# Joint units of attention and feed-forward in the second layer of a two-layer kernel

## The chip, the cores and the metric

One core of one Trainium2 chip runs the whole program in one launch. The metric is the device time of one execution in microseconds; the median of three runs is compared, and one further execution was profiled.

## What is computed

Two layers on x of shape 2 x 1024 x 128, each with an attention-like block and a feed-forward block, and a layer norm after every residual sum. Layer 0 (time mixing with a scan, then a routed mixture of experts) is not touched here. Layer 1 is self-attention with 16 heads of 8 channels, in which query and key are the same projection and a hash mask is added to the scores, and then eight dense experts whose outputs are summed:

```python
scores = einsum('bhqd,bhkd->bhqk', qkh, qkh) / sqrt(DH) + mask   # 2 batches, 16 heads, 1024 x 1024
ctx = softmax(scores) @ v
x = layernorm(x + ctx)
for wg, wu, wd in experts:                                       # 8 experts, 128 -> 512 -> 128
    acc += (silu(x @ wg) * (x @ wu)) @ wd
x = layernorm(x + acc)
```

## The kernel before

Every engine has its own program, written out by hand, and semaphores order them. In layer 1 all of attention runs first, then all of the feed.

**Attention** (`attend`, from line 1676). The 16 heads of a batch stand in four groups of four; with two batches that is eight groups G, numbers 4 to 7 being batch 1. A group is 16 units: two halves of 512 queries, and in each half eight tiles kt of 128 keys. One unit on TensorE is four score matmuls (`scores`, line 1855: 32 rows by 128 columns of the array, one per head, each into a bank of its own) and four value matmuls (`values`, line 1881: 128 rows by 32 columns, in two passes as their operands are f32), the values two units behind the scores. ScalarE takes exp of two heads at a time (line 1743, 128 x 1024), so two exponentials per unit. PSUM has eight banks of 512 columns: six for scores (three pairs), two for the values of the two halves. Beside the units TensorE turns what the next group needs: q and k sides (`turn`, line 1483, four transposes each) and the outputs of a half (`turn_out`, line 1839); VectorE takes these out of PSUM (lines 1475, 1479, 1766, 1755 and 1758). Once per group VectorE splits the weights of one expert into an f16 high part and an f16 low part (`split`, lines 1770 and 1772); SP's queue fetches each expert's weights when the split two before it is done. Between the two batches lies a branch (`rescue`) that is not taken with these inputs.

**Feed** (`feed`, from line 1956). Four chunks c of 512 tokens, in each 8 experts times 4 slices of 128 hidden columns: 32 steps a chunk, 128 in all, numbered n. A step on TensorE is three matmuls into a gate bank and three into an up bank (line 2217; the products of high and low parts), and three adds (line 2203) of step n - 3 into the chunk's sum bank. ScalarE takes Silu of the gate (line 2119) and later rounds the product to f16 (`high`, line 2113). VectorE multiplies (line 2157) and forms the low part (line 2150). Gate and up have two banks each, used in turn. Before a chunk, x is normed on VectorE, turned on TensorE (line 2069) and split into high and low; after it the sums are turned (line 2189), normed and stored.

Of the kernel before, what the change touches and what calls it, by code (L numbers as in the profile page):

```python
# [1430 lines left out]
def sides(nc, g, ctx):  # L1431
# [40 lines left out]

    def take_q(dve, G, half, ps):
        dve.wait_ge(q_turned, 2 * G + half + 1)
        nc.vector.tensor_copy(qT[:, G % 2, half * CH:(half + 1) * CH], ps).then_inc(qT_ready, 1)
# [23 lines left out]
    stage.clear, stage.prepare, stage.take_q, stage.take_k = clear, prepare, take_q, take_k  # L1499
# [175 lines left out]
def attend(nc, g, a, m, ctx, pj, pr, rescued, following):  # L1675
# [18 lines left out]
    EXB = 4  # L1694

# [6 lines left out]
    slot = lambda n: pb[:, 2 * (n % SLOTS):2 * (n % SLOTS) + 2, :]  # L1702
    pv_bank = lambda half: pb[:, 6 + half, :]

# [5 lines left out]
    o_ready = sem("at_o_ready")  # L1710
# [23 lines left out]

    def scalar(act):
        for u in range(B * UPB):
            G, half, kt = of_unit(u)
            for pair in range(PAIRS):
                n = u * PAIRS + pair
                act.wait_ge(s_ready, 2 * (n + 1))  # L1740
                if pair == 0 and u >= EXB:
                    act.wait_ge(pv_done, u - EXB + 1)
                nc.scalar.activation(ex[:, u % EXB, 2 * pair:2 * pair + 2, :], slot(n), ACT.Exp).then_inc(exp_done, 1)  # L1743
            if u == 1:
                pj.take_x(act, 2, pv_bank(1))
            if u == 7:
                pj.take_x(act, 3, pv_bank(1))
            if G == NG - 1 and half == 0 and kt == 5:
                following.take_x(act, 0, pv_bank(1))
# [12 lines left out]

    def vector(dve):
        def take_pv(G, half):
            dve.wait_ge(pv_done, G * UPG + (half + 1) * GT)
            nc.vector.tensor_copy(oT[:, half * CH:(half + 1) * CH], pv_bank(half)).then_inc(oT_ready, 1)

        def split(e):
            dve.wait_ge(raw1_in[e % 2], (e // 2 + 1) * 48)
            nc.vector.tensor_scalar(g.w1h[:, e, :], raw1[:, e % 2, :], W_SCALE, None, ALU.mult).then_inc(high_ready, 1)  # L1770
            dve.wait_ge(high_ready, e + 1)
            nc.vector.scalar_tensor_tensor(out=g.w1l[:, e, :], in0=raw1[:, e % 2, :], scalar=W_SCALE, in1=g.w1h[:, e, :],  # L1772
                                           op0=ALU.mult, op1=ALU.subtract).then_inc(raw1_used, 1)

# [6 lines left out]
        def first_half(G):  # L1781
            if G == 0:
                pj.stats(dve, 3)
                pj.norm(dve, 3)
                pj.take_qkv(dve, 2, 0, pv_bank(1))
                pj.take_qkv(dve, 2, 1, pv_bank(1))
            elif G != HG:
                take_pv(G - 1, 1)
                take_out(dve, G - 1, 1, pv_bank(1))
# [9 lines left out]
            if G < NG - 1:  # L1799
                pr.prepare(dve, G + 1)  # L1800
            else:
                following.norm_in_stats(dve, 0)
                following.norm_in(dve, 0)
            split(G)

        def second_half(G):
            take_pv(G, 0)
            take_out(dve, G, 0, pv_bank(0))
            if G < NG - 1:
                take_sides(G + 1)  # L1810
            else:
                following.norm_in_stats(dve, 1)
                following.low_x(dve, 0)
# [5 lines left out]
            if G == 2:  # L1819
                pj.bits_first(dve, 1)  # L1820
                pj.bits_last(dve, 1)

        for G in range(NG):
            first_half(G)
            second_half(G)
            if G == HG - 1:
                take_pv(G, 1)
                take_out(dve, G, 1, pv_bank(1))
                rescued.vector(dve)
        take_pv(NG - 1, 1)  # L1830

    def last_out(dve):
        take_out(dve, NG - 1, 1, pv_bank(1))

    def turn_out(pe, G, half):
        pe.wait_ge(oT_ready, HALVES * G + half + 1)
        for i in range(TPC):
            t = half * TPC + i
            last = nc.tensor.transpose(pv_bank(half)[:, i * P:(i + 1) * P], oT[:, t * P:(t + 1) * P], g.ident[:, :])  # L1839
        last.then_inc(o_turned, 1)  # L1840

    def tensor(pe):
        def scores(u):
            G, half, kt = of_unit(u)
            if kt == 0:
                pe.wait_ge(qT_ready, HALVES * G + half + 1)
            if half == 0 and kt % TPC == 0:
                pe.wait_ge(kT_ready, HALVES * G + kt // TPC + 1)
            if u >= 1:
                pe.wait_ge(exp_done, u * PAIRS - 1)  # L1850
            for pair in range(PAIRS):
                for i in range(2):
                    h = 2 * pair + i
                    part = slice(h * AUG, (h + 1) * AUG)
                    nc.tensor.matmul(slot(u * PAIRS + pair)[:, i, :], kT[part, G % 2, kt * P:(kt + 1) * P],  # L1855
                                     qT[part, G % 2, half * CH:(half + 1) * CH], start=True, stop=True).then_inc(s_ready, 1)

        def bank_free(G, half):
# [11 lines left out]
            if half == 1 and HG <= G < NG - 1:  # L1870
                pe.wait_ge(o_ready, HALVES * G)
            if half == 1 and G == NG - 1:
                pe.wait_ge(following.xh_ready, 1)

        def values(u):
# [4 lines left out]
            for h in range(HPG):  # L1880
                last = nc.tensor.matmul(pv_bank(half)[h * AUG:(h + 1) * AUG, :], va[:, G % 2, kt, h, :], ex[:, u % EXB, h, :],  # L1881
                                        start=(kt == 0), stop=(kt == GT - 1))
            last.then_inc(pv_done, 1)

        def aside(u):
            G, half, kt = of_unit(u)
            if half == 0 and kt == 3 and G not in (0, HG):
                turn_out(pe, G - 1, 1)
# [24 lines left out]
            if G == NG - 1 and half == 0 and kt == 5:  # L1913
                pe.wait_ge(o_ready, HALVES * G)
                following.turn_x(pe, 0, pv_bank(1))
            if half == 1 and kt == 3:
                turn_out(pe, G, 0)
            if half == 1 and G < NG - 1:
# [13 lines left out]
        for b in range(B):  # L1932
            for u in range(b * UPB, (b + 1) * UPB):
                scores(u)
                if u >= b * UPB + LAG:
                    values(u - LAG)
                aside(u)
            for u in range((b + 1) * UPB - LAG, (b + 1) * UPB):
                values(u)
            if b == 0:  # L1940
                turn_out(pe, HG - 1, 1)
                rescued.tensor(pe)

    def turn_last(pe):
        turn_out(pe, NG - 1, 1)
    stage.sync = sync
    stage.gpsimd = gpsimd
    stage.scalar = scalar
    stage.last_out = last_out
    stage.turn_last = turn_last  # L1950
    stage.vector = vector
    stage.tensor = tensor
    return stage

def feed(nc, g, a, m, ctx):
# [10 lines left out]
    LAG = 3  # L1967
    STEPS = E * HC
    silu, h32, hh, hl, sums = m.silu, m.h32, m.hh, m.hl, m.sums
# [8 lines left out]
    pb = g.pb  # L1978
    gate_ps = lambda k: pb[:, 2 * (k % 2), :]
    up_ps = lambda k: pb[:, 2 * (k % 2) + 1, :]  # L1980
    sum_ps = lambda c: pb[:, 4 + c % 2, :]
# [7 lines left out]
    xT_ready = sem("fd_xT_ready")  # L1989
# [4 lines left out]
    silu_ready = sem("fd_silu_ready")  # L1994
    h_ready = sem("fd_h_ready")
# [5 lines left out]
    sums_turned = sem("fd_sums_turned")  # L2001
    out_vare_ready = sem("fd_out_vare_ready")
# [5 lines left out]
    def whole(eng, step, beside):  # L2008

        for c in range(NC):  # L2010
# [24 lines left out]
    def norm_stats(link, mv, of):  # L2035
        for i in range(TPC):
            last = nc.vector.bn_stats(stats[:, i, :], of[:, i * C:(i + 1) * C])  # L2037
        link(last)
        for i in range(TPC):
            last = nc.vector.bn_aggr(mv[:, i, :], stats[:, i, :])  # L2040
        link(last)

    def norm_in_stats(dve, c):
        link = chain(dve, dve_step, steps)
        b, t0, rows = c // CPB, (c % CPB) * TPC, slice(c * TPC, (c + 1) * TPC)
        zc = z[:, c % 2, :]
        link(nc.vector.tensor_tensor(  # L2047
            zc.rearrange("p (t g n) -> p t g n", t=TPC, g=HG),
            g.x0[:, rows, :].rearrange("p t (g n) -> p t g n", g=HG),
            g.ctx[:, b * HG:(b + 1) * HG, t0:t0 + TPC, :, :].rearrange("p g t h d -> p t g (h d)"), ALU.add))  # L2050
        norm_stats(link, mv_in, zc)
        nc.vector.tensor_scalar(vare[:, 0, :], mv_in[:, :, 1], LN_EPS, None, ALU.add).then_inc(in_vare_ready, 1)
# [8 lines left out]
    def low_x(dve, c):  # L2061
        dve.wait_ge(xh_ready, c + 1)
        nc.vector.tensor_tensor(g.xl[:, c * CH:(c + 1) * CH], xT[:, :], g.xh[:, c * CH:(c + 1) * CH],
                                ALU.subtract).then_inc(xl_ready, 1)
# [14 lines left out]
    def gpsimd(pool):  # L2079
# [15 lines left out]
        for c in range(NC):  # L2095
            if c >= 1:
                rsqrt_out(c - 1)
            if c < NC - 2:
                rsqrt_in(c + 2)
        rsqrt_out(NC - 1)  # L2100

    def scalar(act):
        def take_sums(c):
            act.wait_ge(summed, c + 1)
            if c >= 1:
                act.wait_ge(sums_turned, c)
            nc.scalar.activation(sums[:, :], sum_ps(c), ACT.Copy, scale=1.0 / W_SCALE).then_inc(sums_ready, 1)

        def high(n, k):

            act.wait_ge(h_ready, n + 1)
            wait(act, added, n - LAG)
            nc.scalar.activation(hh[:, k, :], h32[:, k % 2, :], ACT.Copy).then_inc(hh_ready, 1)  # L2113

# [308 lines left out]
```

## Time and profile before

| | us |
|---|---|
| median of 3 runs (847.97 to 853.43) | 851.15 |
| the profiled execution, its own time | 853.61 |
| its span, from first to last instruction | 852.1 |
| busy in it: TensorE / ScalarE / VectorE | 761.5 / 608.9 / 532.5 |
| attention of batch 0, first to last exponential | 329.6 to 456.1 |
| attention of batch 1 | 462.7 to 588.7 |
| feed, steps 0 to 63 (chunks 0 and 1) | 588.9 to 714.5 |

A row of a timeline gives the start in us from the span's start, the duration in us, the engine (PE is TensorE's matmuls, PEld its weight loads, ACT ScalarE, DVE VectorE), the line, and how many equal instructions were merged into the row (x4). Matmuls are pipelined and their ends are modelled; the distance from one start to the next tells what one costs. Idle time before an instruction and what ended it stand in brackets.

### The profile page before, as it was taken

To read this page: it belongs to the slowest core of one execution; us is meant where nothing else is said; L and a number is where in the kernel's file an instruction comes from. 1 tells how busy PE (TensorE), PEld (TensorE's weight loads), DVE (VectorE), ACT (ScalarE), POOL (GpSimd) and SP (SyncE) were. 2 spreads that over 40 slices of the span, in tenths; PEclk is the share of its full clock that TensorE was granted. 3 is DMA by queue.
4 is the path that set the end of the run, shared out by engine and by line. 5 is a ranking of instruction groups with operands and counts; after the bars stand their busy time and mean duration, and the time that the engine had idled before them with its cause. 6 is when DMAs were issued, how large, how long until landed. Compare 5 with 4: busy or idle time off the path is not lost.

```text
span 852.1 us, 15264 instructions
## 1 busy us (share of the span) xinstructions
PE 761.5 (89%) x5339; PEld 387.5 (45%) x5339; DVE 532.5 (62%) x1147; ACT 608.9 (71%) x957; POOL 65.1 (8%) x79
## 2 busy tenths in 40 slices
PE   5687868999999988998986889889999999999996
PEld 2365655777776664222222222223444444444442
DVE  3777876777888874444454032334767777776775
ACT  5644436788988866999996999998565565565553
POOL 2432320100001000000000000000000000000000
PEclk9878987999999998999998999999999999999998
DMA  7100000000000002101110110000000000000000
GB/s 236 52 1 1 0 8 1 2 2 2 2 2 2 2 1 75 38 1 38 38 38 3 38 37 2 2 1 1 0 1 1 0 13 1 0 13 1 0 13 13
DMA packets 18107, 14.49 MB, mean 17 GB/s; under 512 B 1093, under 2 KB 14840, under 8 KB 18040
## 3 DMA queue, kind: packets, MB, share of 16 engines
q1 hardware_dynamic: 18040, 13.60, 5.3%
q8 instruction: 42, 0.69, 0.3%
q14 instruction: 25, 0.20, 0.1%
HBM read 12.55 MB, written 1.05 MB: 16 GB/s over the span
## 4 chain that ended last, share of the span: by engine, by line
PE 37%; ACT 14%; issue 8%; DVE 3%; POOL 0%; POOLq 0%; DVEq 0%; ACTq 0%
PE pb L2217 16%; ACT ex_scores L1743 13%; PE pb L2203 7%; PE pb L1881 6%; PE pb L1855 4%; PE pb L1483 2%; PE pb L1839 1%; PE pb L1374 1%; DVE fd_stats L2037 0%; PE pb L2069 0%; DVE fd_hl L2150 0%; DVE moe L2047 0%; ACT ex_scores L2119 0%; DVE w1l L1772 0%; DVE ex_scores L2157 0%
## 5 line engine op out<-in xcount | busy, mean ns | idle before, releaser
L1743 ACT ACTIVATE ex_scores<-pb 128x1024 f32<-128x1024 f32 x256 | 239.2, 1060 | 21.0 <-PE pb L1855 18.9
L2119 ACT ACTIVATE ex_scores<-pb 128x512 f32<-128x512 f32 x128 | 76.5, 597 | 101.5 <-PE pb L2217 101.5
L1881 PE MATMUL pb<-ex_scores,va 128*32 128x512 f32 x1024 | 139.3, 618 | 0.4 <-ACT ex_scores L1743 0.4
L2157 DVE SCALAR_TENSOR_TENSOR ex_scores<-pb,ex_scores 128x512 f32<-128x512 f32 x128 | 88.5, 691 | 70.6 <-PE pb L2217 54.9
L949 ACT ACTIVATE h<-pb,cols 128x512 f32<-128x512 f32 x128 | 89.7, 701 | 36.0 <-issue 17.3
L967 DVE TENSOR_TENSOR hl<-h,hh 128x512 f16<-128x512 f32 x128 | 87.5, 706 | 31.4 <-ACT hh L950 30.4
L2217 PE MATMUL pb<-xh,w1h 128*128 128x512 f16 x256 | 97.0, 379 | 0.7 <-DVE ex_scores L2157 0.7
L2217 PE MATMUL pb<-xl,w1h 128*128 128x512 f16 x256 | 97.0, 379 | 0.0
L2217 PE MATMUL pb<-xh,w1l 128*128 128x512 f16 x256 | 97.0, 379 | 0.0
L924 PE MATMUL pb<-w0h,hh 128*128 128x128 f16 x512 | 91.2, 224 | 2.3 <-DVE hl L967 2.2
L1855 PE MATMUL pb<-qT,kT 32*128 32x512 f32 x512 | 66.8, 511 | 29.3 <-ACT ex_scores L1743 21.5
L924 PE MATMUL pb<-w0l,hh 128*128 128x128 f16 x512 | 91.2, 224 | 0.0
L924 PE MATMUL pb<-w0h,hl 128*128 128x128 f16 x512 | 91.2, 224 | 0.0
L950 ACT ACTIVATE hh<-pb,cols 128x512 f16<-128x512 f32 x128 | 90.2, 705 | 0.0
L2150 DVE TENSOR_TENSOR fd_hl<-ex_scores,fd_hh 128x512 f16<-128x512 f32 x128 | 87.2, 681 | 0.1
L2113 ACT ACTIVATE fd_hh<-ex_scores 128x512 f16<-128x512 f32 x128 | 79.6, 622 | 2.1 <-DVE ex_scores L2157 2.1
L1855 PEld LDWEIGHTS pb<-qT,kT 32*128 32x128 f32 x512 | 25.5, 187 | 107.8 <-ACT ex_scores L1743 83.5
L924 PEld LDWEIGHTS pb<-w0h,hh 128*128 128x128 f16 x512 | 51.4, 100 | 5.5 <-DVE hl L967 2.7
L924 PEld LDWEIGHTS pb<-w0l,hh 128*128 128x128 f16 x512 | 51.5, 101 | 3.0
L924 PEld LDWEIGHTS pb<-w0h,hl 128*128 128x128 f16 x512 | 51.5, 101 | 0.0
L911 PE MATMUL pb<-xh,w0h 128*128 128x512 f16 x128 | 49.2, 385 | 0.3 <-issue 0.3
L911 PE MATMUL pb<-xl,w0h 128*128 128x512 f16 x128 | 49.3, 385 | 0.0
(266 smaller groups left out, 1081.9 us busy)
## 6 DMA issues: line engine op xcount, KB each, us to landing
raw<-in_L_ffn_w_dram SPq DMA_DIRECT2D x16, 256.0 KB, 6.1
at_raw<-in_L_ffn_Wg_dram SPq DMA_DIRECT2D x8, 256.0 KB, 2.7
at_raw<-in_L_ffn_Wu_dram SPq DMA_DIRECT2D x8, 256.0 KB, 3.0
at_raw<-in_L_ffn_Wd_dram SPq DMA_DIRECT2D x8, 256.0 KB, 3.8
x<-in_L_attn_x_dram SPq DMA_DIRECT2D x4, 256.0 KB, 3.3
out_dram<-moe SPq DMA_DIRECT2D x4, 256.0 KB, 2.3
w_v<-in_L_attn_W_value_dram SPq DMA_DIRECT2D x1, 256.0 KB, 3.9
w_k<-in_L_attn_W_key_dram SPq DMA_DIRECT2D x1, 256.0 KB, 4.0
```

What stands on the lines that cost most here:

```text
L911: last = nc.tensor.matmul(hid_bank(k), lhs[:, e, w], rhs[:, x], start=(i == 0), stop=(i == 2))
L924: last = nc.tensor.matmul(out_bank(q)[:, tok], lhs[:, q % 2, k, tok], rhs[:, e, w2], start=(k == 0 and j == 0), stop=(k == HC - 1 and j == 2))
L949: nc.scalar.activation(h32[:, k, :], hid_bank(k), ACT.Relu, scale=1.0 / W_SCALE, bias=b1)
L950: nc.scalar.activation(hh[:, q % 2, k, :], hid_bank(k), ACT.Relu, scale=1.0 / W_SCALE, bias=b1).then_inc(hh_ready, 1)
L967: nc.vector.tensor_tensor(hl[:, q % 2, k, :], h32[:, k, :], hh[:, q % 2, k, :], ALU.subtract).then_inc(hl_ready, 1)
L1743: nc.scalar.activation(ex[:, u % EXB, 2 * pair:2 * pair + 2, :], slot(n), ACT.Exp).then_inc(exp_done, 1)
L1855: nc.tensor.matmul(slot(u * PAIRS + pair)[:, i, :], kT[part, G % 2, kt * P:(kt + 1) * P], qT[part, G % 2, half * CH:(half + 1) * CH], star ...
L1881: last = nc.tensor.matmul(pv_bank(half)[h * AUG:(h + 1) * AUG, :], va[:, G % 2, kt, h, :], ex[:, u % EXB, h, :], start=(kt == 0), stop=(kt ...
L2113: nc.scalar.activation(hh[:, k, :], h32[:, k % 2, :], ACT.Copy).then_inc(hh_ready, 1)
L2150: nc.vector.tensor_tensor(hl[:, k, :], h32[:, k % 2, :], hh[:, k, :], ALU.subtract).then_inc(hl_ready, 1)
L2157: nc.vector.scalar_tensor_tensor(out=h32[:, k % 2, :], in0=up_ps(k), scalar=1.0 / W_SCALE, in1=silu[:, k % 2, :], op0=ALU.mult, op1=ALU.mu ...
L2217: last = nc.tensor.matmul(ps, lhs[:, bass.ds(e, 1), w], rhs[:, x], start=(i == 0), stop=(i == 2))
```

## The change

Batch 0's attention stays as it is. Batch 1's attention is run jointly with feed steps 0 to 60 in 64 joint units w: unit w has attention unit w of batch 1 and, from w = 3 on, feed step n = w - 3. Steps 61 to 63 follow by themselves, and chunks 2 and 3 as before.

- PSUM in the joint part: two score pairs (four banks), one bank for values (both halves), one gate bank, one up bank, one sum bank. Every turn beside the units (outputs, q and k sides, x, sums) goes through the gate bank; TensorE waits first until VectorE has read the gate, and the next gate waits until VectorE has taken the turned block.
- Scores: the two matmuls of a pair wait for the exponential that frees that pair's banks; the first pair stands before the values, the second after them. Values come one unit behind.
- Silu is made from tanh: ScalarE takes tanh(g/2), VectorE forms (tanh + 1) * g and then multiplies with up and 1/2. So VectorE has one instruction of 128 x 512 more per step.
- The taking of turned x, its rounding and its low part are on VectorE in the joint part. `prepare` of the next group is cut into five parts in five units.
- The splits of experts 0 to 6 lie in batch 0 (two per group), that of expert 7 ahead of the joint units.

```diff
 at.scalar / at.vector / at.tensor (batch 0):
-            if G < NG - 1:
-                pr.prepare(dve, G + 1)
-            else:
-                following.norm_in_stats(dve, 0)
-                following.norm_in(dve, 0)
-            split(G)
+            pr.prepare(dve, G + 1)
+            split(dve, 2 * G)
...
+            if 2 * G + 1 < E - 1:
+                split(dve, 2 * G + 1)
...
+    def joint_scalar(act):
+        for w in range(UPB):
+            n = w - BEGIN - 1
+            exponential(act, UPB + w, 0)
+            if n >= 0:
+                following.tanh_of(act, n, n % HC, gate_ps)
...
+            exponential(act, UPB + w, 1)
+            if n >= 1:
+                following.high(act, n - 1, (n - 1) % HC)
...
+    def joint_vector(dve):
+        following.norm_in_stats(dve, 0)
+        following.norm_in(dve, 0)
+        following.copy_x(dve, 0, side_ps)
+        following.high_x(dve, 0)
+        following.low_x(dve, 0)
+        split(dve, E - 1)
+        for w in range(UPB):
+            n = w - BEGIN - 1
+            G, at = HG + w // UPG, w % UPG
+            if n >= 0:
+                following.gated_product(dve, n, n % HC, gate_ps, up_ps)
+            if at == 0 and w > 0:
+                take_pv(dve, G - 1, 1, joint_pv)
+            if at == 1 and w > 1:
+                take_out(dve, G - 1, 1, side_ps)
+            if at == GT:
+                take_pv(dve, G, 0, joint_pv)
+            if at == GT + 1:
+                take_out(dve, G, 0, side_ps)
+            if G < NG - 1 and at in (11, 12):
+                pr.take_q(dve, G + 1, at - 11, side_ps)
+            if G < NG - 1 and at in (13, 14):
+                pr.take_k(dve, G + 1, at - 13, side_ps)
...
+            if n >= 1:
+                following.low(dve, n - 1, (n - 1) % HC)
...
+    def joint_tensor(pe):
+        def next_scores(u, pair):
+            if u == UPB:
+                pe.wait_ge(exp_done, UPB * PAIRS)
+            else:
+                pe.wait_ge(exp_done, u * PAIRS + pair - 1)
+            scores(pe, u, pair)
...
+        for w in range(UPB):
+            n = w - BEGIN
+            G, at = HG + w // UPG, w % UPG
+            if w < UPB - 1:
+                next_scores(UPB + w + 1, 0)
+            if w >= 1:
+                joint_values(UPB + w - 1)
+            if at == 1 and w > 1:
+                side_free(n - 1)
+                turn_out(pe, G - 1, 1, side_ps)
...
+            if w < UPB - 1:
+                next_scores(UPB + w + 1, 1)
+            if n >= following.LAG:
+                following.joint_add(pe, n - following.LAG)
...
+            if at == 1 and w > 1:
+                pe.wait_ge(o_ready, HALVES * G)
...
+            if n >= 1:
+                pe.wait_ge(following.gated, n)
+            following.gate(pe, n, gate_ps)
+            if n >= 1:
+                pe.wait_ge(following.h_ready, n)
+            following.up(pe, n, up_ps)
+        joint_values(B * UPB - 1)
...
+    def gated_product(dve, n, k, gate_ps, up_ps):
+        dve.wait_ge(silu_ready, n + 1)
+        nc.vector.scalar_tensor_tensor(out=silu[:, k % 2, :], in0=silu[:, k % 2, :], scalar=1.0, in1=gate_ps,
+                                       op0=ALU.add, op1=ALU.mult).then_inc(gated, 1)
+        dve.wait_ge(up_ready, n + 1)
+        dve.wait_ge(gated, n + 1)
+        wait(dve, hl_ready, n - 1)
+        nc.vector.scalar_tensor_tensor(out=h32[:, k % 2, :], in0=up_ps, scalar=0.5 / W_SCALE ** 2, in1=silu[:, k % 2, :],
+                                       op0=ALU.mult, op1=ALU.mult).then_inc(h_ready, 1)
```

## Rows read from the trace of the kernel before

**Rows 1.** The page's first line.

```profile
span 852.1 us, 15264 instructions
```

**Rows 2.** Windows: batch 1's attention, two chunks of feed; busy of PE, PEld, DVE, ACT, POOL.

```profile
463.50:587.70 124.20, 108.50 (x840) 31.37 (x837) 39.98 (x98) 120.35 (x131) 2.41 (x2) 0.95 0.05 14
588.90:714.50 125.60, 124.92 (x587) 57.43 (x586) 91.78 (x172) 73.58 (x133) 3.03 (x3) 1.00 0.01 3
```

**Rows 3.** The exponentials' line in batch 1: count, min/median/max ns, first and last start.

```profile
L1743 ACT ACTIVATE ex_scores<-pb x128: 1017/1044/1203, 463.6 to 586.5; 128x1024 f32<-128x1024 f32 x128
```

**Rows 4.** Timeline of attention units of batch 1, TensorE.

```profile
482.37 0.50 PE L1855 MATMUL pb<-qT,kT 32*128 32x512 f32 x4 [0.34 <-ACT ex_scores L1743]
...
484.21 0.50 PE L1855 MATMUL pb<-qT,kT 32*128 32x512 f32 x4 [0.34 <-ACT ex_scores L1743]
```

**Rows 5.** Timeline of batch 0, where TensorE runs without a wait.

```profile
402.15 0.66 PE L1839 MATMUL pb<-ident,x 128*128 128x128 f32 x4
402.73 0.19 PEld L1855 LDWEIGHTS pb<-qT,kT 32*128 32x128 f32 x4 [0.17 <-issue]
402.74 0.51 PE L1855 MATMUL pb<-qT,kT 32*128 32x512 f32 x4
...
403.18 1.06 PE L1881 MATMUL pb<-ex_scores,va 128*32 128x512 f32 x8
```

**Rows 6.** Timeline of a feed step: gate, activation, next gate.

```profile
640.30 0.38 PE L2217 MATMUL pb<-xh,w1h 128*128 128x512 f16 x1
...
641.15 0.60 ACT L2119 ACTIVATE ex_scores<-pb 128x512 f32<-128x512 f32 x1 [0.83 <-PE pb L2217]
...
642.24 0.38 PE L2217 MATMUL pb<-xh,w1h 128*128 128x512 f16 x1
```

**Rows 7.** Timeline of TensorE: attention to feed, a turn between steps, step 64.

```profile
587.70 1.06 PE L1881 MATMUL pb<-ex_scores,va 128*32 128x512 f32 x8 [0.39 <-ACT ex_scores L1743]
588.70 0.39 PE L2186 MATMUL pb<-xh,fd_eye 128*128 128x512 f16 x1
...
594.75 0.60 PE L1839 MATMUL pb<-ident,x 128*128 128x128 f32 x4
595.18 0.38 PE L2217 MATMUL pb<-xh,w1h 128*128 128x512 f16 x1
...
714.48 0.38 PE L2217 MATMUL pb<-xh,w1h 128*128 128x512 f16 x1
```

**Rows 8.** Timeline of TensorE at the start of batch 1.

```profile
462.73 0.80 PE L1855 MATMUL pb<-qT,kT 32*128 32x512 f32 x4 [3.77 <-issue]
...
471.56 0.50 PE L1855 MATMUL pb<-qT,kT 32*128 32x512 f32 x4
```

**Rows 9.** Window between the batches; the number before DMA share is the granted clock.

```profile
461.00:471.30 10.30, 6.33 (x32) 1.60 (x32) 5.16 (x14) 7.08 (x8) 0.00 (x0) 0.50 0.21 65
```

**Rows 10.** The page's groups of the feed on ScalarE and VectorE.

```profile
L2157 DVE SCALAR_TENSOR_TENSOR ex_scores<-pb,ex_scores 128x512 f32<-128x512 f32 x128 | 88.5, 691 | 70.6 <-PE pb L2217 54.9
...
L2150 DVE TENSOR_TENSOR fd_hl<-ex_scores,fd_hh 128x512 f16<-128x512 f32 x128 | 87.2, 681 | 0.1
L2113 ACT ACTIVATE fd_hh<-ex_scores 128x512 f16<-128x512 f32 x128 | 79.6, 622 | 2.1 <-DVE ex_scores L2157 2.1
```

**Rows 11.** Groups of ScalarE by shape: tanh in layer 0, the table load.

```profile
L303 ACT ACTIVATE ex<-pb 128x512 f32<-128x512 f32 x4 | 2.4, 592 | 4.0 <-PE pb L541 4.0
...
L2119 ACT ACT_TABLE_LOAD x1 | 1.3, 1283 | 0.0
```

**Rows 12.** Groups of VectorE by shape in attention: the weight split.

```profile
L1772 DVE SCALAR_TENSOR_TENSOR w1l<-at_raw,w1h 128x1536 f16<-128x1536 f32 x8 | 14.1, 1758 | 0.3
...
L1770 DVE TENSOR_SCALAR w1h<-at_raw 128x1536 f16<-128x1536 f32 x8 | 7.6, 954 | 0.0
```

**Rows 13.** Timeline of VectorE at the end of batch 0's third group.

```profile
430.04 0.69 DVE L1766 COPY x<-pb 128x512 f32<-128x512 f32 x1
432.91 0.26 DVE L1755 RECIPROCAL at_rden<-pb 128x16 f32<-128x16 f32 x1 [2.18 <-PE pb L1839]
```

More of the change, by code:

```diff
@@ L1733, in gpsimd, with exponential @@
         pj.hash_root(pool, 1)
+    def exponential(act, u, pair):
+        n = u * PAIRS + pair
+        act.wait_ge(s_ready, 2 * (n + 1))
+        if pair == 0 and u == UPB:
+            act.wait_ge(pv_done, UPB)
+        elif pair == 0 and u < UPB and u >= EXB:
+            act.wait_ge(pv_done, u - EXB + 1)
+        elif pair == 0 and u >= UPB + JOINT_EXB:
+            act.wait_ge(pv_done, u - JOINT_EXB + 1)
+        nc.scalar.activation(ex_of(u)[:, 2 * pair:2 * pair + 2, :], slot(n), ACT.Exp).then_inc(exp_done, 1)
     def scalar(act):
-        for u in range(B * UPB):
-            G, half, kt = of_unit(u)
+        for u in range(UPB):
             for pair in range(PAIRS):
[L1739 to L1743, printed above, removed]
+                exponential(act, u, pair)
             if u == 1:
@@ L1869, in bank_free, with early_values @@
                 pe.wait_ge(pj.n1_ready, 2)
[L1870 to L1875, printed above, removed]
+        def early_values(u):
             G, half, kt = of_unit(u)
@@ L1879, in values @@
                 bank_free(G, half)
[L1880 to L1883, printed above, removed]
+            values(pe, u, pv_bank(half))
         def aside(u):
             G, half, kt = of_unit(u)
-            if half == 0 and kt == 3 and G not in (0, HG):
-                turn_out(pe, G - 1, 1)
+            if half == 0 and kt == 3 and G != 0:
+                turn_out(pe, G - 1, 1, pv_bank(1))
             if G == 0 and half == 0:
@@ L1930, in aside @@
                     pr.turn_k(pe, G + 1, 1, pv_bank(0))
[L1932 to L1942, printed above, removed]
+        for u in range(UPB):
+            both_scores(u)
+            if u >= LAG:
+                early_values(u - LAG)
+            aside(u)
@@ L2008, in whole @@
     def whole(eng, step, beside):
-        for c in range(NC):
+        for c in range(FIRST_WHOLE, NC):
             for k in range(HC):
@@ L2094, in gpsimd @@
         rsqrt_in(1)
[L2095 to L2113, printed above, removed]
+        rsqrt_out(0)
@@ new lines, in gpsimd, with take_sums, silu_of @@
+        rsqrt_in(2)
+        rsqrt_in(3)
+        for c in range(1, NC):
+            rsqrt_out(c)
+    def take_sums(act, c):
+        act.wait_ge(summed, c + 1)
+        if c >= 1:
+            act.wait_ge(sums_turned, c)
+        nc.scalar.activation(sums[:, :], sum_ps(c), ACT.Copy, scale=1.0 / W_SCALE).then_inc(sums_ready, 1)
+    def silu_of(act, n, k, ps):
+        act.wait_ge(gate_ready, n + 1)
+        wait(act, h_ready, n - 1)
+        nc.scalar.activation(silu[:, k % 2, :], ps, ACT.Silu, scale=1.0 / W_SCALE).then_inc(silu_ready, 1)
@@ L2159, in step @@
-            if not (isinstance(n, int) and n == 0):
-                low(n - 1, (k - 1) % HC)
-        def beside(c, part):
-            if part == 0 and c == 0:
-                before.last_out(dve)
-            if part == 0 and c < NC - 1:
+            product(dve, n, k, up_ps(k))
+            low(dve, n - 1, (k - 1) % HC)
+        def beside(c, part):
+            if part == 0 and c == FIRST_WHOLE:
+                norm_in_stats(dve, c + 1)
+            if part == 1:
+                stats_out(dve, c - 1)
+                spread_out(dve, c - 1)
+            if part == 1 and c < NC - 1:
@@ new lines, in vector, with half_products @@
+        low(dve, NC * STEPS - 1, HC - 1)
+        stats_out(dve, NC - 1)
+        spread_out(dve, NC - 1)
+        norm_out(dve, NC - 1)
+    def half_products(pe, c, e, k, ps, lo, done):
+        x = slice(c * CH, (c + 1) * CH)
+        w = slice(lo + k * P, lo + (k + 1) * P)
+        for i, (lhs, rhs) in enumerate(((g.w1h, g.xh), (g.w1h, g.xl), (g.w1l, g.xh))):
+            last = nc.tensor.matmul(ps, lhs[:, bass.ds(e, 1), w], rhs[:, x], start=(i == 0), stop=(i == 2))
+        last.then_inc(done, 1)
@@ new lines, in turn_sums, with gate, up @@
+    def turn_sums(pe, c, ps):
+        pe.wait_ge(sums_ready, c + 1)
+        for i in range(TPC):
+            last = nc.tensor.transpose(ps[:, i * P:(i + 1) * P], sums[:, i * P:(i + 1) * P], g.ident[:, :])
+        last.then_inc(sums_turned, 1)
+    def gate(pe, n, ps):
+        if n % STEPS == 0:
+            pe.wait_ge(xl_ready, n // STEPS + 1)
+        half_products(pe, n // STEPS, n % STEPS // HC, n % HC, ps, 0, gate_ready)
+    def up(pe, n, ps):
+        half_products(pe, n // STEPS, n % STEPS // HC, n % HC, ps, H, up_ready)
@@ L2213, in step @@
[L2213 to L2218 removed]
+            pe.wait_ge(silu_ready, n - 1)
+            pe.wait_ge(h_ready, n - 1)
@@ L2247, in feed @@
+        end(pe, NC - 1)
+        turn_sums(pe, NC - 1, sum_ps(NC - 1))
     stage.sync = sync
```

492 lines of the change are left out of this document (329 added, 163 removed).

## The prediction

> **What bounds the kernel now.** I read the windows by stage first, then the exponentials' line, then two timelines of TensorE. The page's span [rows 1] is 852.1 us, the execution's own time 853.61, so 1.5 lie around the span; the median of the runs is 851.15. The change touches the stretch from the first scores of batch 1 (462.73 [rows 8]) to the end of feed step 63, the last step of the first two chunks; step 64 starts at 714.48 [rows 7]. That is 251.75 us. In the windows [rows 2] it is two stages with different limits: attention of batch 1, where ScalarE is busy 120.35 of 124.20, and 64 feed steps, where TensorE is busy 124.92 of 125.60. The idea to be priced is to overlap them, so the reader is to see how much each engine really has free. ScalarE: 128 exponentials of 1.04 [rows 3], of which an attention unit has two. TensorE in such a unit [rows 4]: scores start at 482.37, the next at 484.21, 1.84 us later. In it scores cost 0.44 up to the start of the values (402.74 to 403.18 [rows 5]) and values 1.00 up to what follows them without a wait (587.70 to 588.70 [rows 7]), together 1.44, so TensorE is free for only 0.4. A feed step [rows 6] is 1.94 us (640.30 to 642.24): nine matmuls of 512 columns, one every 0.215, with no gap.
>
> **The joint unit.** 61 of the 64 units of batch 1 take one feed step in. On TensorE a unit is, in its order: scores of one pair, values of the unit before, scores of the other pair, three adds, three gate, three up.
> - Values: 1.00, as now.
> - Feed: 9 matmuls, 1.94, as now. Entering it from another layout is in the 1.00 of the values, which an f16 matmul follows there; I take scores to end no differently.
> - Scores: the four matmuls now go out together and take 0.44 to the start of what follows. The trace never shows a pair alone. Bounds: 0.22, if the price goes by the number of matmuls; 0.44, if it goes by the stream. Four of 512 columns are done in 0.51 [rows 5], where four of the feed's one after another would need 4 x 0.215 = 0.86 before the last one's tail; so they run side by side, each on its 32 rows, and two will last as long as four. I take 0.44 each, 0.88 a unit. The Trainium skill says the same of a span ("TensorE: Matmul & The Clock Gate", Measured speedup vs the span model: the duration of one matmul plus some 4 ns for each further tile, and four such tiles sped up 3.07 times); by that a pair would be 0.43, and splitting gives half the packing away.
> - One more change of layout, from up (128x128) to scores (32x128): the nearest is transposes to scores, 402.15 to 402.74 [rows 5]: 0.59 for four transposes, where the same four between feed matmuls lengthen a step from 1.94 to 2.38 only, by 0.43 (594.75 to 595.18 [rows 7]). So 0.16 go to two switches there. Bounds 0 and 0.16; I take 0.09, a little over one switch. The Trainium skill names a cause ("TensorEngine Tiling (Array Packing)", Key Properties: a change of tiling mode drains the engine). The new unit changes layout four times, an attention unit now twice, a feed step never.
>
> Sum: 0.88 + 1.00 + 1.94 + 0.09 = 3.91 us. One attention unit and one step apart are 1.84 + 1.94 = 3.78. So the overlap recovers 0.4 and the split and the extra switch cost 0.44 + 0.09.
>
> **Is something slower than TensorE in that unit?** ScalarE has two exponentials, a tanh (0.592 on the same shape [rows 11]) and the rounding to f16 (0.622 [rows 10]): 2 x 1.04 + 0.59 + 0.62 = 3.3. Layer 0 already alternates Tanh and Exp, and the only table load after the kernel's first instructions is the one ahead of the first Silu [rows 11]; so alternation costs nothing. VectorE has two products (0.69 each) and the low part (0.68): 2.06 [rows 10]. The longest loop runs through one gate bank: the last gate matmul starts 0.43 after the first, the activation 0.42 later (two pitches after 640.30 is 640.73; 641.15 [rows 6]), tanh 0.6, exponential of the second pair 1.04, some 0.1 of signalling, then on TensorE scores 0.44 and adds 0.65 to the next gate: 3.7. It fits below 3.91, but by 0.2 only. The two new waits on TensorE (gate waits for the first product of the step before, up for the second) come at 0.42 + 0.43 + 0.6 + 0.7 + 0.1 = 2.25 and about 3.0 after the gate's start, against 3.91 and 4.55 at which they are asked: no stall, and adds and scores queued behind them are not late. Values one unit behind instead of two wait for the exponential before the last one, done long before.
>
> **Side work.** Turns of q, k, output, x and sums (four transposes each) were mostly covered, as TensorE had idle time in attention; in a TensorE-bound unit each adds its 0.59 [rows 5]. There are 22 after the first gate (7 outputs, 12 sides, two x, one sums): 22 x 0.59 = 13.0. The gate must wait until VectorE has taken the turned block, a copy of 0.69 [rows 13], behind which stand scores 0.44 and adds 0.65: covered by 0.2 to 0.3; without that cover each would cost up to 0.7, 15 us in all.
>
> **Start and end.** The first gate follows the scores of unit 4 and the values of unit 2. Those scores start now at 471.56 [rows 8], and until about there the granted clock is 0.50 [rows 9], the lower level of 1.2 GHz, after TensorE stood idle between the batches. Add 0.44, values 1.00, the second pair 0.44, the turn of x 0.59, and 1 for pairs sent singly at the low clock (an estimate): 475.0, or 12.3 after 462.73. I take it that VectorE's norm, copy and low part of x are ready by then; each microsecond that they lack comes on top. The last weight split (0.95 + 1.76 [rows 12]) then delays the first product by about 1 us, which the up of step 0 and the scores after it cover. From gate 0 to gate 60: 60 x 3.91 = 234.6, less two units without adds (-1.3), plus begin and end of sums (3 x 0.2). Then gate and up of step 60, the last values and a switch: 2.4. Steps 61 to 63 with the last turn: 3 x 1.94 + 0.43 = 6.3. Sum: 12.3 + 234.6 + 13.0 - 0.7 + 2.4 + 6.3 = 267.9, against 251.75: **+16.1**.
>
> **Batch 0.** Seven of the eight splits now lie there, a second one of 2.7 in the latter half of each of three groups. Behind it on VectorE stands the taking of the values (now 430.04 [rows 13]), on which a turn of TensorE waits. VectorE idles 2.18 before the reciprocal that follows; so of 2.7 at most 1 is late, in the third group, where bits are computed first. ScalarE's exponentials have a unit in hand. 0 to 1.2; I take 0.5. Fetching the weights earlier costs nothing: on SP's queue each fetch waits, as now, for the split two before it, and only the four output stores stand behind. What follows step 64 is the same work.
>
> Sum: +16.6, that is 868.7 for the span and 870.2 for an execution like the profiled one, which lay 2.5 above the median; from the median, 868.
>
> **Rivals.**
> 1. *A pair costs half.* If score matmuls are paid by number, a unit is 3.91 - 0.44 = 3.47, and 60 units save 26: 868 - 26 = 842, faster. Place: the two score groups. For it: nothing shows a pair alone. Against: four run in 0.51 [rows 5]. It decides below 3.49 a unit (25 us off the sum). 10%.
> 2. *Part of the loads and switches is hidden*, as denser work lets weights be loaded ahead. The scores' load is 0.19 and stands at the scores' start, not before (402.73 and 402.74 [rows 5]). Hidden in both pairs it would save about 0.1 each: 3.71, or 868 - 12 = 856, within 1% of no change. Any unit of 3.49 to 3.77 gives that. The Trainium skill has a rule for it ("TensorE: Matmul & The Clock Gate", Step-by-step: what each phase is for): the queue pulls weight loads ahead of matmuls in flight if the row groups do not conflict. The row speaks against it across a change of layout. 18%.
> 3. *The loop through the one gate bank, or the taking of turned blocks, sets the pace*: the covers above are 0.2 each. At 4.11 a unit: +12, 880. For it: tanh, exponential, scores and gate lie in one loop. 12%.
>
> **How the numbers follow.** Forecast (TensorE-bound, 3.80 to 4.00 a unit, 861 to 873) 60%, predicted 868. The range takes in rival 3 and most of rival 2: 853 to 881. About 1% (8.5 us) is what can be told from no change: faster 0.10, same 0.18, slower 0.72.
>
> **What would show it.** In the stretch of the joint units TensorE is busy above 95% at a granted clock of 1.00 (2.4 GHz), the gates' starts lie 3.9 apart (4.5 with a turn), ScalarE idles 0.6 a unit ahead of tanh. A pair of scores followed by values 0.44 after its start confirms the main term; 0.22 refutes it. TensorE idle before gate or scores, released by ScalarE or VectorE, would be rival 3. Step 64 near 731 instead of 714.48 with an unchanged rest would confirm the whole; a shift at the first scores of batch 1 would put it on batch 0. Wrong would be the forecast if units come out below 3.77.

## The result, and the profile after

| | before | after |
|---|---|---|
| median, us (4 runs each) | 850.15 (847.97 to 853.43) | 864.67 (862.34 to 867.88) |
| ratio | | 1.017, 95% interval 1.0122 to 1.0218 |
| span of the profiled execution | 852.1 | 863.3 |
| first scores of batch 0 (end of layer 0) | 329.02 | 324.60 |
| first scores of batch 1 | 462.73 | 458.38 |
| feed step 64 begins | 714.48 | 725.39 |
| stretch between the last two | 251.75 | 267.02 |

The kernel is slower by 14.5 us at the median. The stretch that the change rebuilds grew by 15.3, the rest behind it by 0.3 (137.9 against 137.6, from step 64 to the end of the span), batch 0 by 0.06. The profiled executions differ by 11.2 only, since layer 0, in which nothing was changed, happened to end 4.4 earlier in the one after; the last section comes back to that.

The window of the joint units, with the columns of [rows 2]:

```profile
475.00:715.00 240.00, 239.98 (x1313) 85.81 (x1311) 150.99 (x287) 172.63 (x236) 3.02 (x3) 1.00 0.01 2
```

TensorE is busy 239.98 of 240 us at a granted clock of 1.00. ScalarE, which was busy 120.35 of 124.20 in the attention of batch 1 [rows 2], is now busy 172.63 of 240. The bound has moved from ScalarE in one half and TensorE in the other to TensorE alone. One unit without a turn and the part of the next that has one, from the timeline of the changed kernel (line 2448 is gate and up, 2370 the tanh, 1776 the exponential, 1958 scores, 1964 values, 2468 adds, 1946 a turn; PEld are weight loads):

```profile
519.88 0.38 PE L2448 MATMUL pb<-xh,w1h 128*128 128x512 f16 x1
...
520.73 0.60 ACT L2370 ACTIVATE ex_scores<-pb 128x512 f32<-128x512 f32 x1 [1.55 <-PE pb L2448]
...
520.96 0.38 PE L2448 MATMUL pb<-xh,w1l 128*128 128x512 f16 x1
521.23 1.02 ACT L1776 ACTIVATE ex_scores<-pb 128x1024 f32<-128x1024 f32 x1
521.27 0.18 PEld L1958 LDWEIGHTS pb<-qT,kT 32*128 32x128 f32 x2 [0.42 <-issue]
521.27 0.50 PE L1958 MATMUL pb<-qT,kT 32*128 32x512 f32 x2
...
521.70 1.06 PE L1964 MATMUL pb<-ex_scores,va 128*32 128x512 f32 x8
...
522.65 1.03 ACT L1776 ACTIVATE ex_scores<-pb 128x1024 f32<-128x1024 f32 x1
...
522.70 0.50 PE L1958 MATMUL pb<-qT,kT 32*128 32x512 f32 x2
...
523.13 0.39 PE L2468 MATMUL pb<-fd_hh,w1h 128*128 128x512 f16 x1
...
523.78 0.38 PE L2448 MATMUL pb<-xh,w1h 128*128 128x512 f16 x1
...
526.60 0.66 PE L1946 MATMUL pb<-ident,x 128*128 128x128 f32 x4
...
527.18 0.50 PE L1958 MATMUL pb<-qT,kT 32*128 32x512 f32 x2
...
528.27 0.38 PE L2448 MATMUL pb<-xh,w1h 128*128 128x512 f16 x1
```

Gate to gate is 519.88 to 523.78, 3.90 us. A pair of scores occupies TensorE for 0.43 (521.27 to 521.70, and again 522.70 to 523.13), as long as all four did in [rows 5], 0.44. Values take 1.00 (521.70 to 522.70), and the matmuls of adds, gate and up start 0.215 apart (their pitch). In the next unit the turn adds 0.58 (526.60 to 527.18), and gate to gate is 4.49. Of the 60 intervals between gate 0 and gate 60, 33 are 3.9 and 21 are 4.5 us.

### The profile page after: what moved, and what is told of

Its sections match the earlier page's. It is cut to its first block, busy times and chain, and to the rows that moved or that the text cites. A ratio compares the mean times of both kernels' runs of the same rounds, so it can differ in the third digit from the quotient of the medians.

```text
span 863.3 us, 14753 instructions
## 1 busy us (share of the span) xinstructions
PE 786.3 (91%) x5339; PEld 387.2 (45%) x5339; DVE 578.6 (67%) x1215; ACT 604.4 (70%) x951; POOL 64.2 (7%) x79
## 4 chain that ended last, share of the span: by engine, by line
PE 47%; issue 6%; ACT 6%; DVE 2%; POOLq 0%; POOL 0%; DVEq 0%; ACTq 0%
PE pb L2448 16%; PE pb L1964 11%; PE pb L2468 8%; PE pb L1958 8%; ACT ex_scores L1776 6%; PE pb L1505 2%; PE pb L1946 1%; PE pb L1374 1%; DVE w1l L1821 0%; PE pb L2323 0%; DVE x L1815 0%; DVE w1h L1819 0%; DVE ks L1416 0%; PE pb L2457 0%; POOLq L2549 0%
## 5 line engine op out<-in xcount | busy, mean ns | idle before, releaser
L1776 ACT ACTIVATE ex_scores<-pb 128x1024 f32<-128x1024 f32 x256 | 250.4, 1039 | 22.3 <-PE pb L1958 21.1
L1958 PE MATMUL pb<-qT,kT 32*128 32x512 f32 x512 | 96.4, 504 | 17.5 <-ACT ex_scores L1776 10.9
L924 PE MATMUL pb<-w0h,hh 128*128 128x128 f16 x512 | 88.6, 221 | 2.3 <-DVE hl L967 2.2
L2401 DVE SCALAR_TENSOR_TENSOR ex_scores<-ex_scores,pb 128x512 f32<-128x512 f32 x61 | 42.0, 688 | 72.4 <-ACT ex_scores L2370 72.4
L924 PE MATMUL pb<-w0h,hl 128*128 128x128 f16 x512 | 88.6, 221 | 0.0
L924 PE MATMUL pb<-w0l,hh 128*128 128x128 f16 x512 | 88.5, 220 | 0.0
L1958 PEld LDWEIGHTS pb<-qT,kT 32*128 32x128 f32 x512 | 36.0, 185 | 117.3 <-ACT ex_scores L1776 77.6
L2396 DVE SCALAR_TENSOR_TENSOR ex_scores<-pb,ex_scores 128x512 f32<-128x512 f32 x67 | 46.3, 691 | 35.9 <-PE pb L2448 28.4
```

The lines of the kernel that those rows point to most:

```text
L924: last = nc.tensor.matmul(out_bank(q)[:, tok], lhs[:, q % 2, k, tok], rhs[:, e, w2], start=(k == 0 and j == 0), stop=(k == HC - 1 and j == 2))
L1776: nc.scalar.activation(ex_of(u)[:, 2 * pair:2 * pair + 2, :], slot(n), ACT.Exp).then_inc(exp_done, 1)
L2396: nc.vector.scalar_tensor_tensor(out=h32[:, k % 2, :], in0=ps, scalar=1.0 / W_SCALE, in1=silu[:, k % 2, :], op0=ALU.mult, op1=ALU.mult).th ...
```

## The experiments

Theory A: TensorE's own work sets the joint unit. Splitting the scores doubles their price, because two matmuls side by side take as long as four, and the turns, which were covered before, are paid in full. Rivals: scores are paid by number; the loop through the one gate bank (gate, tanh, exponential, scores, adds, gate) sets the pace; the turns are covered as before. The first two columns of numbers are distances in each kernel's own trace, so layer 0's drift is not in them; the time is the median or the single run.

| kernel | unit without / with turn | stretch | time |
|---|---|---|---|
| before | - | 251.75 | 849 to 850 |
| after | 3.90 / 4.49 | 267.02 | 864.67 |
| four scores together | 3.48 / 4.2 to 4.3 | 247.38 | 845.04 |
| the same, ScalarE's order kept | 4.51 / 5.2 to 5.3 | 307.68 | 905.53 |
| ScalarE's order alone | 3.90 / 4.49 | 265.93 | 864.72 |
| turns issued twice | 3.90 / 4.92 | 275.93 | 876.92 |
| tanh taken twice | 4.00 / 4.5 | 271.59 | 872.63 |
| Silu by its table | 5.67 / 5.67 | 366.00 | 964.78 |
| four together, up before gate | 3.48 / 4.0 | 242.22 | 838.89 |
| the same, feed one unit earlier | 3.48 / 4.0 | 241.90 | 840.49 |

**Four scores together.**

```diff
             if w < UPB - 1:
-                next_scores(UPB + w + 1, 0)
+                pe.wait_ge(exp_done, (UPB + w + 1) * PAIRS)
+                scores(pe, UPB + w + 1, 0)
+                scores(pe, UPB + w + 1, 1)
             if w >= 1:
                 joint_values(UPB + w - 1)
...
-            if w < UPB - 1:
-                next_scores(UPB + w + 1, 1)
...
             exponential(act, UPB + w, 0)
+            exponential(act, UPB + w, 1)
             if n >= 0:
                 following.tanh_of(act, n, n % HC, gate_ps)
...
-            exponential(act, UPB + w, 1)
```

> Undoes the split alone: in each joint unit the four score matmuls stand together at the unit's start, behind the second exponential of the unit before, and ScalarE takes both exponentials ahead of the tanh. Theory A (TensorE sets the unit, and a pair of scores costs the same 0.43 as four): the unit falls from 3.90 to 3.47 us, 60 units save 26, the stretch from the first scores of batch 1 to feed step 64 falls from 267.0 to about 241, and the kernel takes about 839, less than the kernel before. Theory B (scores are paid by number, so that two pairs cost what four cost together): unit 3.9, kernel 865. Theory C (the loop through the one gate bank sets the unit): the loop loses one exponential of 1.02, but TensorE can gain no more than its free time, so also near 3.9 if something else holds it, 860 to 865.

Ratio to the kernel before 0.9958 (0.9936 to 0.998), 845.04 against 849.0. The timeline of its TensorE and ScalarE:

```profile
542.76 0.38 PE L2448 MATMUL pb<-xh,w1h 128*128 128x512 f16 x1
...
543.60 0.60 ACT L2370 ACTIVATE ex_scores<-pb 128x512 f32<-128x512 f32 x1 [0.43 <-PE pb L2448]
...
544.14 0.51 PE L1958 MATMUL pb<-qT,kT 32*128 32x512 f32 x4
...
544.59 1.06 PE L1964 MATMUL pb<-ex_scores,va 128*32 128x512 f32 x8
...
546.24 0.38 PE L2448 MATMUL pb<-xh,w1h 128*128 128x512 f16 x1
```

Four scores take 0.45 (544.14 to 544.59), what a pair took in the changed kernel, and the unit falls by one pair, from 3.90 to 3.48 (542.76 to 546.24). Theory A's unit is right; rivals that kept 3.9 fall. The whole came out 6 us above the 839 expected. The turns are the larger part of that: the 21 units with a turn between gates 0 and 60 gained 5.4 together instead of 21 x 0.43 = 9.0. The first gate also came 13.37 after the first scores instead of 12.23; why was not tried. A unit in which a k side is turned (line 1505; VectorE takes the block in line 1501):

```profile
507.71 0.66 PE L1505 MATMUL pb<-ident,ks 128*128 128x128 f32 x4
...
508.20 0.38 PE L2468 MATMUL pb<-fd_hh,w1h 128*128 128x512 f16 x1
...
508.40 0.69 DVE L1501 CAST kT<-pb 128x512 fp32r<-128x512 f32 x1 [0.56 <-PE pb L1505]
...
509.15 0.39 PE L2448 MATMUL pb<-xh,w1h 128*128 128x512 f16 x1
...
513.42 0.39 PE L2448 MATMUL pb<-xh,w1h 128*128 128x512 f16 x1
```

The adds end three pitches after 508.20, at 508.85, but VectorE takes the block from 508.40 for 0.69, and the gate starts at 509.15: 0.30 of waiting (509.15 to 513.42 is 4.27), because the pair of scores that had stood between turn and gate is gone. Where an output is turned, the wait is some 0.1 shorter (units of 4.16).

**The same order on TensorE, ScalarE's order kept.** Only the first two parts of that diff, those on TensorE.

> The same order on TensorE, four scores together at the unit's start, but ScalarE keeps the tanh between the two exponentials. Theory A with its loop: the next scores wait for the second exponential, which waits for the tanh, which waits for the gate of the same unit: 0.43 + 1.00 + 0.65 + 0.43 + 0.42 to the tanh, then 0.5 + 1.02 + 0.05, about 4.5 a unit where no turn stands, 60 x 0.6 = 36 more than after, about 900. If the split costs its 0.43 and nothing stands behind it, as a plain count of TensorE's work has it, 839 as with the other order.

905.53 in a single run.

```profile
539.09 0.39 PE L2448 MATMUL pb<-xh,w1h 128*128 128x512 f16 x1
...
539.95 0.60 ACT L2370 ACTIVATE ex_scores<-pb 128x512 f32<-128x512 f32 x1 [2.04 <-PE pb L2448]
...
540.44 1.02 ACT L1776 ACTIVATE ex_scores<-pb 128x1024 f32<-128x1024 f32 x1
...
541.51 0.51 PE L1958 MATMUL pb<-qT,kT 32*128 32x512 f32 x4 [0.95 <-ACT ex_scores L1776]
...
543.61 0.38 PE L2448 MATMUL pb<-xh,w1h 128*128 128x512 f16 x1
```

The loop now binds: tanh waits for the gate of the same unit (539.95), the exponential behind it ends at 541.46, and only then may the scores start (541.51, 0.95 idle, released by ScalarE). Gate to gate is 4.5, as worked out. So the split has a function: it lets the scores of the next unit start while the tanh waits. With the tanh behind both exponentials it is not needed.

**ScalarE's order alone.** The last two parts of the diff, those on ScalarE, with the scores still split.

> Only ScalarE's order is changed (both exponentials ahead of the tanh); on TensorE the pairs of scores stay split around the values. Theory A (TensorE's work sets the unit, and the gain of four scores together came from the split): the unit stays at 3.90 and the stretch at 267, span 863 to 868. Rival (the gain came from ScalarE's order): unit towards 3.5, stretch near 245, span near 842.

Unit 3.90, gates 0 to 60 in 245.80 us as after, to the hundredth, and 864.72. (Its stretch is 1.09 shorter because the first gate comes 11.14 after the first scores instead of 12.23; the account of the start below comes back to that.) ScalarE's order gains nothing while TensorE has the split to pay for.

**Turns issued twice.** Part of the computation is done twice; the second set of transposes writes the same values.

```diff
-    def turn(src, half, ps, done):
-        for i in range(TPC):
+    def turn(src, half, ps, done, times=1):
+        for i in list(range(TPC)) * times:
...
-        turn(qs, half, ps, q_turned)
+        turn(qs, half, ps, q_turned, 2 if G > HG else 1)
...
-        turn(ks, half, ps, k_turned)
+        turn(ks, half, ps, k_turned, 2 if G > HG else 1)
...
-        for i in range(TPC):
+        for i in list(range(TPC)) * (2 if G >= HG else 1):
             t = half * TPC + i
```

> The transposes of the 19 turns of outputs and q and k sides in the joint part (and of the last output turn) are issued twice, nothing else changes. Theory A (turns lie on the path, since TensorE has no free time): each adds four transposes at 0.11, 0.43, so 20 x 0.43 = 8.6, the joint unit with a turn grows from 4.49 to 4.92, kernel near 873, span near 872. Theory of cover (the turn hides behind VectorE taking the block or behind ScalarE): no change, 865.

```profile
529.25 0.38 PE L2448 MATMUL pb<-xh,w1h 128*128 128x512 f16 x1
...
532.06 1.09 PE L1946 MATMUL pb<-ident,x 128*128 128x128 f32 x8
533.09 0.50 PE L1958 MATMUL pb<-qT,kT 32*128 32x512 f32 x2
...
534.17 0.38 PE L2448 MATMUL pb<-xh,w1h 128*128 128x512 f16 x1
```

A unit with a doubled turn is 4.92 (529.25 to 534.17), 0.43 above 4.49, and the stretch grew by 8.9 where 8.6 was expected: four transposes more, on the path in full. The kernel's 876.92 is 4 above what was expected, of which layer 0 makes 2.5 (first scores at 327.11).

**Tanh taken twice.** One more tanh per step, into a buffer that nobody reads.

```diff
+    spare = sb("fd_spare", [P, CH])
...
+        nc.scalar.activation(spare[:, :], ps, ACT.Tanh, scale=0.5 / W_SCALE)
         nc.scalar.activation(silu[:, k % 2, :], ps, ACT.Tanh, scale=0.5 / W_SCALE).then_inc(silu_ready, 1)
```

> ScalarE takes each joint tanh twice, the first into a spare buffer: 0.5 to 0.6 us more per unit in the loop gate, tanh, second exponential, scores, adds, gate. The recorded prediction had that loop at 3.7 of 3.91, so it would become 4.2 to 4.3: some 38 units without a turn grow by 0.3 to 0.4, +11 to +15, kernel 876 to 880. The trace of the changed kernel says otherwise: the second exponential ends at 522.25 and its scores start at 522.70, 0.45 free, of which the second tanh takes 0.49 at its pitch: +0.05 to 0.1 a unit, +2 to +4, kernel 866 to 869.

In its timeline gate and up are line 2450, the two tanhs 2371 and 2372.

```profile
539.88 0.38 PE L2450 MATMUL pb<-xh,w1h 128*128 128x512 f16 x1
...
540.73 0.60 ACT L2371 ACTIVATE fd_spare<-pb 128x512 f32<-128x512 f32 x1 [0.56 <-PE pb L2450]
...
541.22 0.59 ACT L2372 ACTIVATE ex_scores<-pb 128x512 f32<-128x512 f32 x1
...
541.70 1.03 ACT L1776 ACTIVATE ex_scores<-pb 128x1024 f32<-128x1024 f32 x1
...
542.78 0.50 PE L1958 MATMUL pb<-qT,kT 32*128 32x512 f32 x2
...
543.88 0.38 PE L2450 MATMUL pb<-xh,w1h 128*128 128x512 f16 x1
```

Gate to gate 4.00 instead of 3.90, stretch +4.6, between the two expectations and near the one from the trace. (The single run lies 8.0 above 864.67, but 2.7 of that are layer 0, whose end came at 327.32.) The second exponential ends at 542.73 and scores start at 542.78: now the loop does set the unit, at 4.00. One tanh costs it 0.49 (540.73 to 541.22), so the loop of the changed kernel is 3.51, and its margin below TensorE's 3.90 was 0.4.

**Silu by its table**, which undoes silu from tanh; VectorE's first instruction stays, as a copy of Silu's result.

```diff
-        nc.scalar.activation(silu[:, k % 2, :], ps, ACT.Tanh, scale=0.5 / W_SCALE).then_inc(silu_ready, 1)
+        nc.scalar.activation(silu[:, k % 2, :], ps, ACT.Silu, scale=1.0 / W_SCALE).then_inc(silu_ready, 1)
...
-        nc.vector.scalar_tensor_tensor(out=silu[:, k % 2, :], in0=silu[:, k % 2, :], scalar=1.0, in1=gate_ps,
-                                       op0=ALU.add, op1=ALU.mult).then_inc(gated, 1)
+        nc.vector.scalar_tensor_tensor(out=silu[:, k % 2, :], in0=gate_ps, scalar=0.0, in1=silu[:, k % 2, :],
+                                       op0=ALU.mult, op1=ALU.add).then_inc(gated, 1)
...
-        nc.vector.scalar_tensor_tensor(out=h32[:, k % 2, :], in0=up_ps, scalar=0.5 / W_SCALE ** 2, in1=silu[:, k % 2, :],
+        nc.vector.scalar_tensor_tensor(out=h32[:, k % 2, :], in0=up_ps, scalar=1.0 / W_SCALE, in1=silu[:, k % 2, :],
```

> Undoes silu from tanh in the joint part: ScalarE takes Silu itself (VectorE's first instruction stays as a copy, so that its load is the same). 
```profile
521.97 1.28 ACT L2370 ACT_TABLE_LOAD   x1
...
523.26 0.60 ACT L2370 ACTIVATE ex_scores<-pb 128x512 f32<-128x512 f32 x1
...
523.88 1.28 ACT L1776 ACT_TABLE_LOAD   x1
...
525.17 1.02 ACT L1776 ACTIVATE ex_scores<-pb 128x1024 f32<-128x1024 f32 x1
```

Two table loads of 1.28 stand in every unit, most units are 5.67, and the stretch is 99 longer. The Trainium skill ("ScalarE: Activation LUTs", What ACT_TABLE_LOAD costs) gives 1283 ns for the load, as here, and a further 1380 ns of draining for a switch. No run here shows that second part: the exponential ahead of the load ends at 521.95, the load starts at 521.97 and Silu at 523.26, 1.3 in all, and the measurement decides. Expected were +114. The turns, paid by TensorE in the other kernels, are covered here again, as TensorE idles (busy 193.79 of 240 in the window of the joint units):

```profile
475.00:715.00 240.00, 193.79 (x952) 66.65 (x953) 111.51 (x211) 234.59 (x252) 2.01 (x2) 0.93 0.00 1
```

Units with a turn are 5.6 to 5.9, most of them 5.67, like those without. Against that, ten units without a turn are 6.1 to 6.6. Each of them overlaps a stretch in which the granted clock is 0.50, the level of 1.2 GHz; it is 0.93 over the window here and 1.00 in the changed kernel. That the clock made them longer was not tried. With Silu by its table instead of the tanh the interleaving costs some 115 us instead of 14.5.

**Up before gate in units with a turn**, on top of four scores together, so that more work stands between the turned block and the gate.

```diff
+            turned = (at == 1 and w > 1) or at == GT + 1 or (G < NG - 1 and 11 <= at <= 14) or w in (15, 39, 63)
+            if turned:
+                pe.wait_ge(following.h_ready, n)
+                following.up(pe, n, up_ps)
...
             following.gate(pe, n, gate_ps)
-            if n >= 1:
-                pe.wait_ge(following.h_ready, n)
-            following.up(pe, n, up_ps)
+            if not turned:
+                if n >= 1:
+                    pe.wait_ge(following.h_ready, n)
+                following.up(pe, n, up_ps)
```

> Four scores together as before in this study, and in units with a turn the up matmuls go ahead of the gate matmuls, so that 0.65 of other work stands between the turned block and the gate that reuses its bank. Theory A (with four scores together a turn costs 0.49 of TensorE and 0.30 of waiting until VectorE has taken the block, as the trace has adds end at 508.85 and the gate start at 509.15): units with a turn fall from 4.25 to about 3.97, 21 x 0.28 = 6 less, 839. Rival: up then waits for the product of the step before instead, which is 0.65 later than the gate's own condition, and the time stays at 845.

In its timeline gate and up are line 2453.

```profile
510.07 0.66 PE L1505 MATMUL pb<-ident,ks 128*128 128x128 f32 x4
...
510.77 0.69 DVE L1501 CAST kT<-pb 128x512 fp32r<-128x512 f32 x1
...
511.21 0.38 PE L2453 MATMUL pb<-xh,w1h 128*128 128x512 f16 x1
...
511.86 0.38 PE L2453 MATMUL pb<-xh,w1h 128*128 128x512 f16 x1
...
515.87 0.38 PE L2453 MATMUL pb<-xh,w1h 128*128 128x512 f16 x1
```

The block is taken from 510.77 while adds and up run (511.21 up, 511.86 gate), and gate to gate is 4.01 (511.86 to 515.87). Ratio 0.9881 (0.9853 to 0.9909), 838.89 against 848.96: this version beats both kernels.

**Feed one unit earlier** (`BEGIN = 2`, x turned in unit 1), on top of that.

> As the one before, and the feed begins one unit earlier (x turned in unit 1, first gate in unit 2, 62 joint steps and two behind them). Theory A: the first three units are bound by ScalarE and by the low clock, not by TensorE's feed work, and x is ready at 463.2, six us before it is turned; so one of the 1.94 us steps behind the joint part goes into a unit that has room for part of it: 1 to 2 less than the one before, 837 to 838. Rival: VectorE's taking and splitting of x is late and the first gate waits for it by as much: same as the one before.

840.49, ratio 0.9906 (0.9882 to 0.9931): no gain, against the 1 to 2 us expected. The first gate did come 1.86 earlier (11.36 after the first scores, against 13.22), but the added step then makes the rest of the joint part later: unit 3 has its gate 1.39 later than in the version before, and from unit 7 on each gate is some 1.6 later (unit 20: 77.06 after the first scores, against 75.45). The step that left the end saves 1.94, so the stretch gained 0.3. The early units had next to no room on TensorE, which is where the expectation failed.

## Why the prediction came out as it did

Forecast 868 (853 to 881), slower; measured 864.67. Its sum for the stretch was 267.9, measured 267.02. The rise of the whole was put at 16.6 and is 14.5 between the medians.

- **The unit, 3.91.** Measured 3.90. Each term holds: pair of scores 0.44 (0.43), values 1.00 (1.00), feed 1.94 (9 pitches), the extra change of layout 0.09: the last up matmul starts at 520.96 and the scores at 521.27, 0.31 less the pitch of 0.215. Entering f16 from scores cost nothing extra, as assumed (the second pair takes 0.43 up to the adds as the first does up to the values).
- **A pair costs half** (rival 1) fell on the trace and on the experiment: putting four together gave back 0.42 a unit. **Hidden loads** (rival 2) fell too: the loads still start with the scores (both at 521.27).
- **Turns, 22 at 0.59.** Measured 0.58 to 0.59 and, by the doubling, on the path in full. The last unit was counted with scores that it doesn't have (3.83 where 4.49 were counted), the larger part of why gates 0 to 60 took 245.8 where 246.9 were summed.
- **The loop, 3.7.** The term was mis-sized: 3.51 by the doubled tanh. The sum used the tanh's duration of 0.6, where the next activation starts 0.50 after it, and 0.1 for a signal that took 0.05. The rows of the kernel before showed the overlap already: two exponentials of 1.04 [rows 3] fit into a unit of 1.84 [rows 4]. That an activation starts some 93 ns before the one ahead of it has ended is also what the Trainium skill says ("ScalarE: Activation LUTs", What ACT_TABLE_LOAD costs), and these rows agree: 0.60 long, the next 0.50 behind. It changed nothing, because both lie below 3.90. For the same reason ScalarE idled 0.96 ahead of the tanh in a unit without a turn (1.55 behind one with a turn), not 0.6.
- **Covered waits.** The gate after a turn was not late in the changed kernel (rival 3 fell). That the cover was the pair of scores shows where they were moved away: up to 0.30 a turn.
- **Start, 12.3, and end, 8.7.** Measured 12.23 and 8.99. That the start fits so closely is partly luck: here the granted clock is 0.50 until 468.8, 10.4 after the first scores. With ScalarE's order alone, where TensorE's program is the same, it is 0.50 only until 467.0, 7.7 after them, and the first gate comes at 11.14; with Silu by its table, where ScalarE's order is that of the changed kernel, it is the same 467.0 and 11.14. At the end the last turn cost 0.77 instead of 0.43 (the gates of steps 61 and 62 lie 2.71 apart). VectorE's x was ready, as assumed, but just so; its low part ends at 470.27 and the first gate starts at 470.60, right behind the scores:

```profile
468.96 1.06 PE L1964 MATMUL pb<-ex_scores,va 128*32 128x512 f32 x8
...
469.58 0.69 DVE L2251 TENSOR_TENSOR xl<-x,xh 128x512 f16<-128x512 f32 x1
...
470.17 0.50 PE L1958 MATMUL pb<-qT,kT 32*128 32x512 f32 x2 [0.15 <-ACT ex_scores L1776]
...
470.60 0.39 PE L2448 MATMUL pb<-xh,w1h 128*128 128x512 f16 x1
...
473.85 0.39 PE L2448 MATMUL pb<-xh,w1h 128*128 128x512 f16 x1
```

  The weight split on VectorE delayed nothing: gate 1 comes 3.25 later, a unit without adds.
- **Batch 0, 0.5.** From these two profiles 0.06, but this term is not settled by them: the granted clock of batch 0 was 0.97 before and 0.99 after, and the same program of batch 0, in all nine profiles with the change, took 133.77 to 134.75 against 133.71, which is 0.06 to 1.04 more. The 0.5 lies within that.
- **What the sum could not hold.** 868.7 was given for the span and 863.3 measured. Of the 5.4 between them 4.4 are layer 0's.

## What to carry to other kernels

Before two stages are interleaved, add up the limiting engine's time per unit with everything it will do in the new order: here the free 0.4 us of TensorE was smaller than the 0.43 that splitting the scores cost, and the turns that had hidden in the idle time came on top. The matmuls that run side by side on separate row groups were paid per batch, not per matmul (0.43 for two, 0.45 for four); keep such a group together, and take the waiting out on the other engine's order instead (both exponentials ahead of the tanh). When a transfer through a shared bank is covered by a piece of work, moving that piece brings the wait back (up to 0.30 a turn here).

## What was not expected of the hardware

Layer 0 is the same code in all ten profiles and ended between 324.42 and 329.02 us. It goes with the granted clock of the same window. Before:

```profile
0.00:324.00 324.00, 275.89 (x2353) 198.29 (x2354) 241.76 (x527) 218.64 (x430) 51.87 (x65) 0.93 0.07 21
```

After:

```profile
0.00:324.00 324.00, 274.99 (x2406) 195.83 (x2406) 245.56 (x537) 218.63 (x430) 51.31 (x65) 0.95 0.07 21
```

The third number from the end is the mean granted clock, 0.93 and 0.95; TensorE is idle now and then in both (276 and 275 busy of 324), and how much of the window ran at the lower level of 1.2 GHz differed from execution to execution. Over the ten profiles the clock of this window is 0.95 in the four in which layer 0 ends at 324.4 to 324.7, 0.94 in three (324.6 to 327.1) and 0.93 in three (327.3 to 329.0). The 4.6 us between the earliest and the latest end are a third of what this change cost, while gates 0 to 60 took 245.80 in two different profiles; so a comparison of two spans says less than the distances within the changed stretch, and of these the ones behind the first gate say most. That the clock is the cause of the drift, and not merely moving with it, was not tried.
